# Gram products in two column halves of TensorE, with four PSUM banks

## The edit

The PSUM tensor `gram` has four banks of 512 values in place of two pairs of banks. A chunk now fills 8 x 54 values of one bank, and chunk n takes bank n % 4. Each product of four samples becomes two products of two samples: 64 columns of weights against 54 moving columns. The first writes to partitions 0 to 63, the second to partitions 64 to 127. Both evictions read the same number of values as before, from the new place. A chunk waits for the evictions of the chunk four before it, where it waited for those of the chunk two before.

```diff
-        gram = psum("gram", [P, 2, CG, P])
+        gram = psum("gram", [P, 4, SB])
...
+        def gram_bank(n):
+            return gram[:, n % 4, 0:CG * 2 * NF].rearrange("p (i f) -> p i f", f=2 * NF)
...
-                if n >= 2:
-                    pe.wait_ge(gram_act, n - 1)
-                    pe.wait_ge(gram_dve, n - 1)
+                if n >= 4:
+                    pe.wait_ge(gram_act, n - 3)
+                    pe.wait_ge(gram_dve, n - 3)
                 for i in range(CG):
-                    four = ct[:, t % 2, c * CG + i, :, :]
-                    ins = nc.tensor.matmul(gram[:, c % 2, i, 0:SPG * NF].rearrange("p (j f) -> p j f", j=SPG),
-                                           four.rearrange("p j f -> p (j f)"), four[:, :, 0:NF], start=True, stop=True)
+                    for h in range(2):
+                        two = ct[:, t % 2, c * CG + i, 2 * h:2 * h + 2, :]
+                        ins = nc.tensor.matmul(gram_bank(n)[64 * h:64 * (h + 1), i, :].rearrange("p (j f) -> p j f", j=2),
+                                               two.rearrange("p j f -> p (j f)"), two[:, :, 0:NF], start=True, stop=True)
                 ins.then_inc(gram_done, 1)
...
                 for j in (0, 1):
                     ins = nc.scalar.copy(z1[QUAD * j:QUAD * (j + 1), c * CG:(c + 1) * CG, :],
-                                         gram[QUAD * j:QUAD * (j + 1), c % 2, :, NF * j:NF * (j + 1)])
+                                         gram_bank(GC * t + c)[QUAD * j:QUAD * (j + 1), :, NF * (j % 2):NF * (j % 2 + 1)])
...
                 for j in (2, 3):
                     ins = nc.vector.tensor_copy(z1[QUAD * j:QUAD * (j + 1), c * CG:(c + 1) * CG, :],
-                                                gram[QUAD * j:QUAD * (j + 1), c % 2, :, NF * j:NF * (j + 1)])
+                                                gram_bank(GC * t + c)[QUAD * j:QUAD * (j + 1), :, NF * (j % 2):NF * (j % 2 + 1)])
```

More of the change, by code:

```diff
@@ L200, in build @@
         prod = psum("prod", [P, SB])
-        gram = psum("gram", [P, 2, CG, P])
+        gram = psum("gram", [P, 4, SB])
         back = psum("back", [P, SB])
         tail_banks = [front[:, i, :, :].rearrange("p f s -> p (f s)") for i in range(2)]
-        tail_banks += [gram[:, i, 4 * k:4 * k + 4, :].rearrange("p g s -> p (g s)") for i in range(2) for k in range(2)]
+        tail_banks += [gram[:, i, :] for i in range(4)]
         tail_banks += [front[:, 0, 1:TCH, :].rearrange("p f s -> p (f s)")]
@@ L275, in spread_ids @@
         def spread_ids(m):
-            return gram[:, m % 4 // 2, 4 * (m % 2):4 * (m % 2) + 4, :].rearrange("p g s -> p (g s)")
+            return gram[:, m % 4, :]
+        def gram_bank(n):
+            return gram[:, n % 4, 0:CG * 2 * NF].rearrange("p (i f) -> p i f", f=2 * NF)
         def products_home(b, m):
```

## What the kernel has to compute

```python
combined = jnp.concatenate([sparse_x, dense_x[:, None, :]], axis=1)   # (2048, 27, 128)
interact = jnp.einsum('bfd,bgd->bfg', combined, combined)
z = interact[:, _TRIU_I, _TRIU_J]                                      # (2048, 351)
h = jnp.concatenate([z, r_dense_x], axis=1)
h = jnp.maximum(h @ W_top1 + b_top1, 0.0)                              # 479 -> 512
h = jnp.maximum(h @ W_top2 + b_top2, 0.0)                              # 512 -> 256
y = h @ W_top3                                                         # 256 -> 1
```

## The kernel as it stood

| | |
|---|---|
| time, median of 3 runs (lowest to highest) | 417.59 us (413.89 to 418.06) |
| the profiled execution's own time | 416.34 us |
| its span | 414.6 us |
| mean granted TensorE clock in it | 0.992 |
| PE busy, share of the span | 377.9 us, 91% |
| PEld busy (weight loads, they overlap PE) | 297.2 us, 72% |
| POOL busy | 286.5 us, 69% |
| DVE busy | 255.3 us, 62% |
| ACT busy | 207.5 us, 50% |

### Profiler output for the unedited kernel

The page is one execution under the profiler, slowest core; times in us unless marked ns, Lnnn a source line. Parts: engine busy times, 40 slices in busy tenths (PEclk is TensorE's granted clock), DMA queues, the critical chain, the costliest instruction groups (busy, mean ns, idle before and its releaser), DMA issues. The chain is left out here.

```text
span 414.6 us, 5889 instructions
## 1 busy us (share of the span) xinstructions
PE 377.9 (91%) x2179; PEld 297.2 (72%) x2179; DVE 255.3 (62%) x451; ACT 207.5 (50%) x345; POOL 286.5 (69%) x300
## 2 busy tenths in 40 slices
PE   4988998878898999999998999999997999996897
PEld 3666785767694776969687685978776666696696
DVE  7988997887778095696849287497744141413050
ACT  4553554735363263554646174555537346664343
POOL 7877777777777777777777777777777777772000
PEclk9999999999998999999999999999999999999899
DMA  7993333232323224233333323432122222120000
GB/s 194 247 281 91 96 84 92 69 85 69 89 72 82 71 57 108 71 82 79 76 85 78 78 53 82 101 72 63 51 53 56 53 51 56 55 52 25 2 0 2
DMA packets 23204, 32.77 MB, mean 79 GB/s; under 512 B 6643, under 2 KB 16502, under 8 KB 23176
## 3 DMA queue, kind: packets, MB, share of 16 engines
q0 software_dynamic: 9344, 19.16, 18.1%
q1 hardware_dynamic: 13832, 13.24, 13.3%
HBM read 32.36 MB, written 0.01 MB: 78 GB/s over the span
## 5 line engine op out<-in xcount | busy, mean ns | idle before, releaser
L357 POOL DMA_INDIRECT gat<-in_tbl,idx x288 | 280.6, 974 | 88.0 <-issue 87.4
L669 DVE TENSOR_SCALAR ring<-idb,rowid 125x516 fp32r<-125x516 int32 x192 | 130.8, 741 | 6.4 <-PE prod L418 5.4
L677 DVE COPY z<-gram 32x216 f32<-32x216 f32 x128 | 49.2, 384 | 133.8 <-PE gram L443 132.2
L443 PEld LDWEIGHTS gram<-ct 128*128 128x128 f32 x1024 | 118.1, 192 | 12.6 <-ACT ct L564 6.5
L443 PE MATMUL gram<-ct 128*128 128x108 f32 x1024 | 120.1, 276 | 6.2 <-ACT ct L564 5.3
L416 PE MATMUL prod<-ring,tab_hi 125*128 125x512 f32 x240 | 97.4, 406 | 2.7 <-ACT oh_last L543 1.2
L418 PE MATMUL prod<-ring,tab_lo 125*128 125x512 f32 x240 | 94.7, 395 | 0.0
L564 ACT COPY ct<-front 128x512 f32<-128x512 f32 (+2 forms) x80 | 74.7, 997 | 6.8 <-PE front L390 5.4
L572 ACT COPY z<-gram 32x216 f32<-32x216 f32 x128 | 42.1, 329 | 55.5 <-PE gram L443 54.2
L416 PEld LDWEIGHTS prod<-ring,tab_hi 125*128 125x128 f32 x240 | 45.2, 188 | 15.8 <-issue 2.5
L390 PE MATMUL front<-ident,gat 128*128 128x128 f32 x288 | 42.5, 277 | 10.5 <-DMA gat<-in_tbl,idx 5.3
(11 more groups left out here) (70 smaller groups left out, 203.1 us busy)
## 6 DMA issues: line engine op xcount, KB each, us to landing
idb<-in_ids_t SPq DMA_DIRECT2D x24, 258.0 KB, 4.1
gat<-in_tbl,idx POOLq DMA_INDIRECT x288, 2.6
oh<-in_tbl SPq DMA_DIRECT2D x3, 448.0 KB
oh<-in_dense_t SPq DMA_DIRECT2D x4, 256.0 KB, 3.4
gat<-in_tbl SPq DMA_DIRECT2D x2, 448.0 KB
h<-in_tbl SPq DMA_DIRECT2D x2, 448.0 KB
w1z<-in_w SPq DMA_DIRECT2D x1, 702.0 KB
w2s<-in_w SPq DMA_DIRECT2D x1, 512.0 KB
```

The source lines that it names most:

```text
L357: nc.gpsimd.indirect_dma_start(out=gat[:, t % GS, i, :], out_offset=None, in_=tables[f][:, :], in_offset=bass.IndirectOffsetOnAxis(ap=idx[ ...
L443: ins = nc.tensor.matmul(gram[:, c % 2, i, 0:SPG * NF].rearrange("p (j f) -> p j f", j=SPG), four.rearrange("p j f -> p (j f)"), four[:, : ...
L669: nc.vector.tensor_scalar(ring[0:OH_P, k, :], idb[0:OH_P, n % IDB, :, 0:IW], rowid[0:OH_P, k:k + 1], None, ALU.is_equal).then_inc(built, 1)
L677: ins = nc.vector.tensor_copy(z1[QUAD * j:QUAD * (j + 1), c * CG:(c + 1) * CG, :], gram[QUAD * j:QUAD * (j + 1), c % 2, :, NF * j:NF * (j ...
```

## A guess before measuring

GpSimd's gathers and TensorE's list, a little behind, were taken to bound the kernel together; the 10 us lag plus some 2 us of the last tile sum to about 12 us, giving 405.5 us, range 400 to 430 us.

## Measured

Faster: a run takes 2.3% less time than it did.

The changed kernel takes 406.14 us (median of 10 runs, 404.25 to 407.88) beside 415.39 us for the kernel before in the same session: a ratio of 0.9768, 95% interval 0.9727 to 0.9809. It is faster by 2.3%. The profiled executions have spans of 405.4 us after and 414.6 us before, 9.2 us apart.

The account below looks back on a forecast made before the run.

Parts of the forecast that it names:

- faster by over 1%: Whole kernel: the case of a time more than 1% below the kernel before, given a chance of 0.58.
- What paced a record: TensorE's Gram records, about 115.5 ns each: 128 columns of weights seem to set the pace as much as moving columns.
- The pair's price: Gram products on TensorE: a pair of half records takes 60 to 90% of one old record, 12 to 47 us off.
- The last tile: Gram products of the last tile on TensorE: some 2 us of their 7.39 us can be given back.
- GpSimd's stream of gathers: GpSimd, 0.94 us a gather with 0.30 us between: last columns there at about 379 us whatever TensorE does.
- The lag: TensorE transposes the last gathered columns at 389.31 us, about 10 us after they are there; that can be given back.
- The strongest way to the other side: Gram halves run one after another, 70 ns each, a pair 140 ns: adds 25 us, about 442 us; slower's chance 0.26.
- The four banks: Gram PSUM banks: they give little, since waits for evictions are nearly absent already.

## Afterwards

### Why the prediction was right

The time forecast was 405.5 us and 406.14 us was measured; faster by over 1% was the likeliest case and it came. From the before time that each is compared with, a gain of 12.1 us was forecast and 9.25 us measured. That the two times lie within 1 us is in part luck: the kernel before took 415.39 us beside the changed one and 417.59 us when the forecast was made, which hides most of the 2.8 us by which the gain fell short.

**The main cause.** The two half products of a pair run side by side in the array, on different halves of its columns. A pair of half records takes 61.6 ns (128 records in 3.94 us) where one full record took 115.5 ns. With both products of a pair put on the same 64 columns, and nothing else changed, a pair took 120 ns (128 records in 7.67 us) and the kernel 422.99 us, slower than before the change. The Trainium skill's page "TensorEngine Tiling (Array Packing)" says under Key Properties that different tiles of the array can load weights and multiply at the same time; the traces agree, 3.94 us against 7.67 us for the same records.

**What paced a record.** The prediction took the 128 columns of weights for as much of the pace as the moving columns. That held: in the kernel before, with the moving columns halved and the weights left whole, a tile took 7.57 us at the full clock, where it takes 7.67 us at that place with all of them. So narrower products win next to nothing by a shorter stream alone; a record of 64 columns of weights costs half of one with 128 when alone (60 against 115.5 ns), and the second half comes nearly free when it goes to the other columns (61.6 ns for the pair). That it is the two loads which overlap is argued from these three paces, and not seen by itself. The page "TensorE: Matmul & The Clock Gate" of the Trainium skill gives, under LDWEIGHTS, the columns divided by 1.2 as a load's nanoseconds; an estimate by it is 107 ns for 128 columns and 53 ns for 64. The paces of 118 and 60 ns that the runs show lie 10 to 13% above that estimate and keep its proportion.

**The pair's price, mis-sized.** The prediction gave a pair 60 to 90% of an old record, and 12 to 47 us off TensorE's list. It was 53%, and the Gram group lost 55.5 us. The last tile, too, gave 3.45 us where 2 us were forecast. The mis-sizing of the pair hardly shows in the end, because the gathers cap what the end can take.

**What the end could take of it.** The prediction said that GpSimd's stream of gathers, 1.25 us each without a stop, caps the gain at TensorE's lag behind it, 10 us, plus the last tile. That was the right bound. One gather less per tile, which takes 17.5 us off GpSimd's list, brought the changed kernel from 406.14 to 386.55 us; the same edit to the kernel before brought 1 to 4 us. Of the 55.5 us that TensorE gained on the Gram products, 25.6 us became idle time, its waits for gathers growing from 5.3 to 20.9 us, and 20.7 us went into longer times of its other groups, of which the lower mean clock (0.949 against 0.992) accounts for 17 us at most, by an estimate from the two means.

**The lag, counted too full.** The step that was too large is that all 10 us of lag would be given back. The distance from the start of the last gather to the last transposes fell by 8.29 us, to 5.40 us; the prediction's own reading, a last gather at 375.62 us that is there at about 379 us, leaves some 3.4 us, so about 2 us of the lag stayed. In this place TensorE still waits 3.15 us for VectorE's pair steps of the tile before (3.07 us before the change), and then come the dense products that stand ahead of the last transposes in its list, part of them at a clock of 0.58 (0.54 before). That these kept the 2 us is read from the order of the list and was not tested. And the last gather was itself 2.61 us later in the profiled execution, from unequal gathers in its first 60 us (45 instructions of GpSimd in them, 47 before). That the change causes this is not shown: the changed kernel with one gather left out in each tile had 47 there.

**The strongest way to the other side.** It had the halves run one after another at 70 ns a record and 442 us in all. On the same columns they do so, at 60 ns a record, for 422.99 us: there was no fixed cost of the size feared. On different columns they overlap, 30.8 ns a record.

**The four banks.** The prediction gave them little, and they gave the time nothing that can be measured: with the waits of two banks put back TensorE waited 12.6 us for ScalarE's evictions, and the kernel took 406.28 us.

### What to carry to other kernels

Where each product is short and its weights change every time, look at what the weight load costs; if the products are independent and need only half of the array's columns, give them to the two halves in turn, because here a pair then cost 53% of a full-width product, and on one half it cost as much as before. Then ask what runs beside TensorE without a stop: here TensorE was only 10 us behind GpSimd's gathers, so 55.5 us of shorter products moved the end by 9 us, and the next gain lies in the number of gathers and no longer in TensorE. To find which engine sets the pace, shorten the other one's list by a known amount in both kernels: 17.5 us of gathers were worth 20 us after the change and 4 us at most before it.

### What the runs showed of the hardware that was not expected

With 128 columns of weights and only 54 moving, the granted clock fell to 0.54, mostly the 1.2 GHz level, in a stretch of Gram products in which TensorE was busy without a pause (12.89 us for a tile instead of 7.57 us at the full clock), and that kernel, which computes half of the products, was 3.9% slower than the one that computes them all. The changed kernel's Gram products kept the full clock (1.00 from 385.81 to 389.70 us in its last tile; none of its 2048 Gram records took more than 263 ns, where records with 128 columns of weights and 54 moving took up to 422 ns), and so did the same records on one half (1.00 in the last tile, 263 ns at most). What tells these apart was not tried.
